# Six shared pairs ahead of the tile loop, earlier pad stores, and a split lower half in the last pass

### What does this kernel compute?

```python
def ffn(x, router_w, experts_bias, w1, w3, w2, sw1, sw3, sw2):   # 8 experts, top 2, H = 512
    xf = x.reshape(-1, 256)                                      # 8192 tokens
    shared_out = (silu(xf @ sw1) * (xf @ sw3)) @ sw2             # every token: the shared expert
    rw, sel = top_k(xf @ router_w.T + experts_bias, 2)
    cw = (one_hot(sel, 8) * softmax(rw)[..., None]).sum(axis=1)
    eo = silu(g) * u                                             # g, u: xf by every expert's w1, w3
    moe_out = einsum('te,teh,ehd->td', cw, eo, w2)
    return moe_out + shared_out
x = layernorm(x + attn(x)); x = layernorm(x + xattn(x, ctx)); x = layernorm(x + ffn(x))
```

### Which lines change?

FILL goes from 5 to 6, so six shared pairs are computed ahead of the tile loop and 26 in the last pass; the steps that finish two pairs are five instead of four. The buffers of the normalized output now lie in two of the tile loop's input buffers. SyncE issues the pad stores once the counts are known, and waits for the scatters behind them instead of ahead of them. In the last pass the lower half of a pair is computed half by GpSimd (the second 512 columns) and half by VectorE (the first 512), the latter in the next step behind the first sum and ahead of c_stt1. The semaphore of the lower half counts halves.

```diff
@@ -33,7 +33,7 @@
 PAD_PLACES = 2 * E + 2
 SH = E * NUNIT
 UNITS = (E + 1) * NUNIT
-FILL = 5
+FILL = 6
 TU = 4
 
 
@@ -235,7 +235,7 @@
         cy = r.ring(3, 2 * W2)
         cx2 = r.ring(2, W2)
         acc = r.ring(2, W2)
-        normed = r.ring(2, W2)
+        normed = [t.bitcast(F32) for t in txT[0:2]]
         ysh = ysh + r.ring(2, W2)
 
 
@@ -329,7 +329,7 @@
             return k // ring
 
         LAST = NP - FILL
-        EXTRA = (5, 10, 15, 20)
+        EXTRA = (4, 8, 12, 16, 20)
 
         def ready(t):
 
@@ -434,12 +434,12 @@
             for q in range(3, FILL):
                 load_first(q)
             sp.wait_ge(cnti_s, 1)
-            for i in range(4):
-                sp.wait_ge(row_out[i], 64 * (NP // 4))
             for e in range(E):
                 at = sp.value_load(cnt_i[0:1, e:e + 1], min_val=0, max_val=ROWS - TR)
                 sp.dma_start(xs[bass.ds(at, TR), :].rearrange("(h p) d -> p h d", h=2), padrow[:, :, :]).then_inc(pad_out, 16)
             sp.wait_ge(table_s, 1)
+            for i in range(4):
+                sp.wait_ge(row_out[i], 64 * (NP // 4))
             sp.wait_ge(pad_out, 16 * E)
             sp.wait_ge(spare_out, 16 * E)
             sp.wait_ge(wlo_s, UNITS)
@@ -552,7 +552,7 @@
 
             def c_lo(f):
                 pool.wait_ge(chi_s, f + 1)
-                g.tensor_tensor(chT[f % 2][:, 1, :], ch32, chT[f % 2][:, 0, :], ALU.subtract).then_inc(clo_s, 1)
+                g.tensor_tensor(chT[f % 2][:, 1, H:2 * H], ch32[:, H:2 * H], chT[f % 2][:, 0, H:2 * H], ALU.subtract).then_inc(clo_s, 1)
 
             for t in range(LAST + 1):
                 f = t + FILL
@@ -796,13 +796,14 @@
             def c_stt2(q):
                 dve.wait_ge(cu_mm, q + 1)
                 dve.wait_ge(cthg_s, q + 1)
-                wait(dve, clo_s, q)
+                wait(dve, clo_s, 2 * q)
                 v.scalar_tensor_tensor(out=ch32, in0=u_ps, scalar=WSCALE ** -2, in1=cthg, op0=ALU.mult, op1=ALU.mult) \
                     .then_inc(ch32_s, 1)
 
-            def c_lo(q):
+            def c_lo(q, n=2):
                 dve.wait_ge(chi_s, q + 1)
-                v.tensor_tensor(chT[q % 2][:, 1, :], ch32, chT[q % 2][:, 0, :], ALU.subtract).then_inc(clo_s, 1)
+                v.tensor_tensor(chT[q % 2][:, 1, 0:n * H], ch32[:, 0:n * H], chT[q % 2][:, 0, 0:n * H], ALU.subtract) \
+                    .then_inc(clo_s, n)
 
             for i in STEPS:
                 a, b, c, d = i, i - 1, i - 2, i - 4
@@ -1025,6 +1026,8 @@
                 f, ks = t + FILL, summed(t)
                 for k in ks[:1]:
                     sums(k)
+                if t:
+                    c_lo(f - 1, 1)
                 c_stt1(f)
                 for k in ks[:1]:
                     rows(k + 1)
@@ -1083,7 +1086,7 @@
                 c_u(q)
 
             def c_down(q):
-                pe.wait_ge(clo_s, q + 1)
+                pe.wait_ge(clo_s, 2 * q + 2)
                 wait(pe, ysh_s, q - 1)
                 for s in range(2):
                     for hch in range(HC):
```

### What does the profiler show before the change?

The page is one execution under the profiler, slowest core; times in us unless marked ns, Lnnn a source line. Parts: engine busy times, 40 slices in busy tenths (PEclk is TensorE's granted clock), DMA queues, the critical chain, the costliest instruction groups (busy, mean ns, idle before and its releaser), DMA issues.

```text
span 1387.3 us, 32777 instructions
## 1 busy us (share of the span) xinstructions
PE 1320.8 (95%) x10495; PEld 1119.8 (81%) x10496; DVE 883.0 (64%) x2232; ACT 616.8 (44%) x1108; POOL 562.9 (41%) x826
## 2 busy tenths in 40 slices
PE   4999999999999999699999999999999999999996
PEld 2788888878888878588888888888888888888874
DVE  3678888888886766345545545545545546877776
ACT  2566666666665553233333333333333334444433
POOL 1235566666566655032222222222222234444442
PEclk8899999999999999899999999999999999999998
DMA  6345566555554333333322222222222226665652
GB/s 195 107 143 169 184 200 195 177 183 180 164 172 134 100 107 108 87 68 78 70 65 69 64 65 69 63 65 70 63 65 69 64 78 201 183 183 187 175 157 69
DMA packets 201025, 167.99 MB, mean 121 GB/s; under 512 B 113954, under 2 KB 160804, under 8 KB 200932
## 3 DMA queue, kind: packets, MB, share of 16 engines
q1 hardware_dynamic: 178036, 122.80, 32.2%
q0 software_dynamic: 12960, 35.54, 7.4%
q10 hardware_dynamic: 9936, 8.46, 1.8%
HBM read 83.18 MB, written 64.91 MB: 107 GB/s over the span
## 4 chain that ended last, share of the span: by engine, by line
PE 52%; POOL 21%; issue 17%; DVE 5%; ACT 2%; DMA 1%; SPq 1%; ACTq 0%; POOLq 0%; DVEq 0%
PE ps L1068 31%; PE ps L1272 14%; POOL expert_rows L511 8%; POOL nrm L489 3%; POOL area L525 3%; PE ps L1092 2%; POOL area L533 2%; POOL nrm L491 1%; POOL nrm L493 1%; DVE area L800 1%; POOL nrm L486 1%; PE ps L1130 1%; POOL area L555 1%; DVE area L1007 1%; PE ps L1142 1%
## 5 line engine op out<-in xcount | busy, mean ns | idle before, releaser
L1068 PE MATMUL ps<-area,wall 128*128 128x256 f16 x4944 | 561.7, 273 | 19.1 <-DMA area<-expert_rows 10.1
L1068 PEld LDWEIGHTS ps<-area,wall 128*128 (+1 forms) x4944 | 481.2, 98 | 84.2 <-issue 26.5
L998 DVE SCALAR_TENSOR_TENSOR area<-area,ps 128x1024 f32<-128x1024 f32 x71 | 86.7, 1222 | 197.2 <-ACT area L705 190.1
L1272 PE MATMUL ps<-wall,area 128*128 x1704 | 197.8, 273 | 3.4 <-issue 3.4
L1272 PEld LDWEIGHTS ps<-wall,area 128*128 128x128 f16 x1704 | 165.4, 98 | 26.8 <-issue 7.8
L548 POOL DMA_INDIRECT expert_out<-area,dest x142 | 138.8, 977 | 81.7 <-POOL dest L543 50.0
L697 ACT CAST area<-area 128x1024 f16<-128x1024 f32 x71 | 74.2, 1045 | 209.4 <-DVE area L992 209.4
L543 POOL TENSOR_TENSOR dest<-second,area 128x2 uint32<-128x2 uint32 x71 | 14.8, 209 | 361.6 <-ACT area L701 332.6
L511 POOL DMA_INDIRECT expert_rows<-area,posr x128 | 128.3, 1002 | 32.5 <-issue 32.5
L705 ACT ACTIVATE area<-ps 128x1024 f32<-128x1024 f32 x71 | 72.7, 1023 | 150.3 <-PE ps L1068 150.3
L995 DVE TENSOR_TENSOR area<-area 128x1024 f16<-128x1024 f32 x71 | 87.0, 1226 | 80.1 <-ACT area L697 80.1
(11 more groups left out here) (154 smaller groups left out, 2016.9 us busy)
## 6 DMA issues: line engine op xcount, KB each, us to landing
area<-expert_out SPq DMA_DIRECT2D x64, 256.0 KB, 3.9
area<-in_wunits SPq DMA_DIRECT2D x54, 256.0 KB, 3.5
area<-in_xT SPq DMA_DIRECT2D x32, 256.0 KB
area<-in_x SPq DMA_DIRECT2D x32, 256.0 KB, 2.9
area<-in_cT SPq DMA_DIRECT2D x32, 256.0 KB, 3.4
area<-in_ctxt SPq DMA_DIRECT2D x32, 256.0 KB, 3.0
x_rows<-area SPq DMA_DIRECT2D x32, 256.0 KB
x_cols<-area SPq DMA_DIRECT2D x32, 256.0 KB, 3.9
```

The source lines that it names most:

```text
L998: v.scalar_tensor_tensor(out=tthg, in0=tthg, scalar=1.0, in1=g_ps, op0=ALU.add, op1=ALU.mult).then_inc(thg_s, 1)
L1068: last = mm(acc_ps[:, hch * TR:(hch + 1) * TR], wunit(e, w * DC + ch, pw, hch * P, (hch + 1) * P), xT[:, at:at + TR], start=ch == 0 and k ...
L1272: last = mm(ty_ps[:, h, :], thT[c.slot(2)][:, pa, at:at + P], wdown(ec, hch, pw), start=hch == 0 and k == 0, stop=hch == HC - 1 and k == 2)
```

### What were the times without the change?

| what | before |
|---|---|
| time, median of 3 | 1391.76 us (1388.1 to 1391.95) |
| profiled execution: its time, its span | 1389.58 us, 1387.3 us |
| mean granted TensorE clock | 0.981 |
| busy: PE, DVE, ACT, POOL | 95%, 64%, 44%, 41% |
| L1068 gate and up matmuls (tiles and shared) | 561.7 us, x4944 |
| L1092 shared down matmuls | 91.7 us, x768 |
| L555 lower half on POOL | 55.3 us, x26, mean 2126 ns |

### What did the forecast say?

The prediction took the hand-over to the tile loop, where TensorE waits 12.1 us, and the nearly full last pass to matter. Gains of 5 + 8 + 3.5 + 2 = 18.5 us, the last two less sure, gave 1374 us, range 1367 to 1382.

### Did it help?

The kernel now needs 1.2% less time.

| | before | after |
|---|---|---|
| time, median | 1390.61 us (4 runs) | 1374.24 us (1371.22 to 1375.13, 4 runs) |
| ratio, 95% interval | | 0.9881 (0.9865 to 0.9897) |
| profiled execution: its time, its span | 1389.58, 1387.3 us | 1374.93, 1372.8 us |
| mean granted clock | 0.981 | 0.990 |
| busy: PE, DVE, ACT, POOL | 95%, 64%, 44%, 41% | 96%, 65%, 45%, 40% |

A forecast was written before the change was run, and what follows sets the result against it.

The forecast's parts named there:

- The hand-over: Between front pass and tile loop: early pads and a sixth pair start tiles some 3 us earlier, slow stretch gains 2: 5 us.
- One pair fewer in the last pass: In the last pass: one shared pair, about 8.0 us long, moves ahead of the tiles, so the pass loses 8.0 us.
- Steps that finish two pairs (two-sum steps): Last pass: GpSimd freed 1.06 us sooner lets ScalarE's tanh start earlier; five steps at 0.5 us replace four at 1.5: 3.5 us.
- The last steps: End of last pass: VectorE's sum, held by GpSimd's pass, gains about 1.06 less half of 1.23 us; 2 us over five steps.
- The way to slower: VectorE paces every last-pass step: 25 at 0.62 us, 15.5 us, giving about 1395 us; slower by over 0.3% had chance 0.03.

### Why was the prediction right?

The forecast was 1374 us, the measured median 1374.24. The main cause of the gain is that TensorE's idle time between the front pass and the tile loop is gone: 12.1 us of waits became 1.1 us, and the first 96 tile matmuls, whose first 7 us had a mean granted clock of 0.66 behind the idle time, take 10.90 us instead of 12.91. That is 13 us, and the runs bear it out: early pad stores and the sixth pair together gave 10.8 us without the split of the lower half and 13.6 us beside it, each uncertain by 2 to 3 us and each less a fifth step that finishes two pairs, 1.05 us with the split and some 2.4 without. That the forecast came within 0.3 us is in part luck: its sum left out a loss of 4.0 us, and most of that was made up by parts that came out better than forecast (1.5 us), by a forecast set 0.7 us above its own sum, and by a kernel before that measured 1.2 us less the second time.

- **The hand-over, forecast 5 us.** The step said that with early pads the tiles' rows come before the sixth pair ends, that the tiles start 3 us earlier and that the slow matmuls behind the idle time go. Right: the tiles start with no wait, 30.3 us after the router's last products instead of 33.6, and the stretch gained 4.8 us in the traces. With the pads asked for behind the scatters again, TensorE waited 4.65 us for the rows, the matmuls were slow again (12.74 us), and the kernel lost 6.0 us (1378.79 us), or 4.7 in the traces. (Behind a run's time, here and below, "in the traces" means one profiled execution of each kernel, counted from the router's last products to the end.)
- **One pair fewer in the last pass, forecast 8 us.** Right: a plain step is 7.86 us in both kernels. It is the same idle time, seen from the other end: the pair costs its time ahead of the tiles, and pays only as far as TensorE is idle there. Early pads alone, with five pairs, already gave 7.9 us, and the sixth pair with late pads 7.6 (measured beside the split); beside early pads the sixth pair was worth 3 us without the split and 5 us with it, each uncertain by some 3 us, and 1.7 and 1.5 us in the traces. The prediction's two terms add up rightly but do not say that either edit alone takes most of it.
- **Steps that finish two pairs (two-sum steps), forecast 3.5 us.** The step said that ScalarE's tanh stands behind a normalization that GpSimd starts late, and that half the work frees GpSimd 1.06 us sooner. Right: in such a step GpSimd's pass went from 2.12 to 1.15 us, and the tanh starts 0.98 us sooner after the gate product. The size held: 2.35 us over a plain step before, 1.05 after, so five cost 5.2 us instead of 9.4 for four. What is left changed its nature: the gate product no longer waits, and the down product waits 0.88 us for VectorE's half, which follows the next sum.
- **The last steps, forecast 2 us.** The step said that the sum on VectorE is held until GpSimd's pass ends, and that a pass of half the length frees it sooner. The mechanism is in the rows (the sum 2.16 to 1.18 us, against 0.66 us for VectorE's half; steps 8.72 to 8.35 us). The first of these steps gave 0.7 us back, so four steps gained only 0.4; the end of the kernel gained 2.5, of which the last pair's shorter chain is 1.5. The other 1.0 is the clock of the last 24 products (4.31 us instead of 5.30) and no gain of the change: behind the same wait of 3.46 us they took 4.11 to 5.30 us in the five kernels that have it.
- **What the sum left out.** It priced VectorE's half in the steps where it takes VectorE's time, and not at the first pair, where it takes VectorE's place in a queue. There the half follows work that waits 3.95 us for transfers, so TensorE waits 3.81 us for a pass of 0.66 us and then runs 24 matmuls in 5.30 us at a clock of 0.50 (4.31 to 4.46 us behind this wait in three other kernels). Up to the first down product this stretch took 4.0 us longer than before. With GpSimd making the whole half of that one pair the kernel took 1369.39 us, 0.9854 of before, 3.7 us better than the change (3.4 in the traces). The sum of 18.5 us was above the 16.4 measured by less than this term: the last steps and the end came out 0.9 us better than forecast, and the two-sum steps 0.6.
- **The way to slower,** VectorE pacing every step of the last pass, did not come about: plain steps have room for 0.66 us, and keep 7.86 us. The split of the lower half is a gain by itself: alone it made the kernel 2.9 us faster (4.0 in the traces), and undone in the changed kernel it cost 5.7 us (4.7).

The Trainium skill, "SBUF — State Buffer", section "SBUF: two separate sides", says that a VectorE instruction with two SBUF inputs and a GpSimd instruction that reads SBUF share one port pair, and that the one that starts first holds it for the whole instruction. This trace agrees: the sum, which reads two SBUF tensors, takes 0.68 us by itself, 2.16 us when it starts 0.52 us into GpSimd's 2.13 us pass, and 1.18 us when it starts 0.52 us into the 1.16 us one; both times it ends some 0.55 us after GpSimd.

What stays open: the worth of the sixth pair beside early pads, 3 or 5 us by the times and 1.5 to 1.7 by the traces, is known to some 3 us only, and the sixth pair without the other two parts was not tried.

### What carries over to other kernels?

Where an engine sits idle between two stages, first ask which wait ends the idle time and whether its cause could start earlier; then fill what is left with work from a stage in which that engine is full. The two compete for the same idle time, so their gains must not be added. Work that is handed to another engine has to be priced at its place in that engine's order as well as by its length, above all in the first round of a stage, where the order may stand behind a transfer.

### What did the runs show of the hardware?

- Pad stores issued while the scatters were still going out took longer to land: a median of 4.9 us from issue to landing instead of 2.5, and the scatters 4.5 instead of 2.9. SyncE's wait for the pads after its last issue, in the views of waits (engine line <- releaser: us in total, times, longest us), before and after:

```profile
SPq L449 <- DMA expert_rows<-padrow: 1.9, 1, 1.9
```

```profile
SPq L446 <- DMA expert_rows<-padrow: 6.5, 1, 6.5
```

  This wait was 4.3 to 6.5 us in the five kernels with early pads and 1.9 to 2.1 us in the three with late ones. So asking for them some 13 us earlier brought the first tile's rows about 7 us sooner (first row loads issued 26.7 us after the router's last products before, 20.0 after).
- Idle TensorE time of about 2 us was followed by slow matmuls in one run and not in another: behind 2.05 us the 24 products of the fifth pair took 4.30 us (five pairs, early pads, split), and behind 1.98 us the same 24 took 2.79 us (early pads alone). The length of the wait does not decide it: behind 2.10 us 48 gate and up products took 5.42 us, against 5.40 without a wait (first pair's lower half whole on GpSimd). What the clock costs behind a short wait differs from run to run of like kernels.
